# Cross attention's weights and first context loaded and split during the stage before it; waits by tile in the mix; sums in front of copies

## The diff under test

`CrossEarly` holds the buffers of cross attention's weights, first context, mask, first query bias and first x. They now have memory of their own. The loads are issued by the first stage, which also splits them: ScalarE makes the hi parts (and scales the weights in place), GpSimd the lo parts, two of 14 pieces a sequence. TensorE forms the value bias product after the first stage's last output, and the first x is read back once the first sequence is stored. In cross attention the waits and steps for these loads and splits are gone, the first sequence's values come in slots 3 to 15 instead of 11 to 23, and the first part of a mix waits for probability chunk 2 alone, with chunk 3 waited for at part 3. ScalarE's squares and VectorE's sums of squares stand ahead of the copies in their slots. The second buffer for normalised rows is now `xb`.

```diff
+            early.loads(sp)
             for i in range(B):
                 if i + 3 < B:
                     sp.wait_ge(s.z_made, i + 2)
                     load(i + 3)
                 s.store_x(sp, i)
+                if i == 2:
+                    sp.wait_ge(s.xo_stored, 16 * 2)
+                    early.load_x0(sp, s.x_out)
+            early.all_loaded(sp)
...
                 pool.tensor_tensor(r[:], ss[:], k.neg_half[:, 0:ST], ALU.pow).then_inc(r_ready, 1)
+                for n in range(2 * i, min(2 * i + 2, len(early.order))):
+                    early.lo(pool, n)
...
                 finish(i)
+            early.bias_product(pe, scps)
...
                     decay(i + 1)
+                for n in range(2 * i, min(2 * i + 2, len(early.order))):
+                    early.hi(act, n)
...
             decayed_out(0)
+            early.bias_rows(dve)
...
             s.norm_dve(dve, B - 1)
+            early.bias_out(dve, scps)
...
+        self.order = [("c", 0), ("c", 1), ("k", 0), ("q", 0), ("c", 2), ("c", 3), ("v", 0), ("q", 1), ("o", 0), ("o", 1),
+                      ("o", 2), ("o", 3), ("q", 2), ("q", 3)]
...
+    def loads(self, sp):
+        a, N = self.a, self.N
+        rows = {"k": a["wk"].rearrange("(c p) n -> p c n", p=P), "v": a["wv"].rearrange("(c p) n -> p c n", p=P),
+                "q": a["wq"].rearrange("(c p) n -> p c n", p=P), "o": a["wo"].rearrange("(c p) n -> p c n", p=P),
+                "c": one(a["ctxT"], 0).rearrange("(c p) e -> p c e", p=P)}
+        for what in self.order:
+            _, (x, y), t_ = self.pieces[what]
+            sp.dma_start(t_[:, x, y], rows[what[0]][:, x, y]).then_inc(self.loaded[what], 16)
+            if what == ("k", 0):
+                sp.dma_start(self.bk_s[:], a["bk"].partition_broadcast(P)).then_inc(self.small_loaded, 16)
+                sp.dma_start(self.bv_c[:], a["bv"]).then_inc(self.small_loaded, 16)
+                sp.dma_start(self.nw[:, 0:1], a["qn"]).then_inc(self.small_loaded, 16)
+                sp.dma_start(self.nw[:, 1:2], a["kn"]).then_inc(self.small_loaded, 16)
+        sp.dma_start(self.bq_c[:], a["bq"][0:N].partition_broadcast(P)).then_inc(self.bq_loaded, 16)
+        sp.dma_start(self.mask[:], a["mask"][0:P, :]).then_inc(self.mask_loaded, 16)
...
+    def load_x0(self, sp, x_out):
+        sp.dma_start(self.x0[:], one(x_out, 0)).then_inc(self.x0_loaded, 16)
+
+    def hi(self, act, n):
+        what = self.order[n]
+        t_, (x, y), w = self.pieces[what]
+        act.wait_ge(self.loaded[what], 16)
+        if what[0] == "c":
+            act.copy(t_[0][:, x, y], w[:, x, y]).then_inc(self.hi_made, 1)
+        else:
+            act.activation(t_[0][:, x, y], w[:, x, y], ACT.Copy, scale=self.WSCALE)
+            act.activation(w[:, x, y], w[:, x, y], ACT.Copy, scale=self.WSCALE).then_inc(self.hi_made, 1)
+
+    def lo(self, pool, n):
+        what = self.order[n]
+        t_, (x, y), w = self.pieces[what]
+        pool.wait_ge(self.hi_made, n + 1)
+        for part in range(2):
+            z = (slice(part, part + 1), y) if what[0] != "o" else (slice(x.start + 2 * part, x.start + 2 * part + 2), y)
+            last = pool.tensor_tensor(t_[1][:, z[0], z[1]], w[:, z[0], z[1]], t_[0][:, z[0], z[1]], ALU.subtract)
+        last.then_inc(self.lo_made, 1)
+
+    def bias_rows(self, dve):
+        dve.wait_ge(self.small_loaded, 16 * 4)
+        dve.scalar_tensor_tensor(self.qk_w[:], self.nw[:, 0:1], float(self.HD) ** -0.5, self.nw[:, 1:2], ALU.mult, ALU.mult)
+        dve.tensor_copy(self.bv_b[:], self.bv_c[:].unsqueeze(2).to_broadcast([P, self.NKV, P])).then_inc(self.bv_ready, 1)
+
+    def bias_product(self, pe, bank):
+        pe.wait_ge(self.bv_ready, 1)
+        pe.wait_ge(self.hi_made, self.order.index(("o", 3)) + 1)
+        for h in range(self.NH):
+            last = pe.matmul(bank[:, 0:D], self.bv_b[:, h // (self.NH // self.NKV), :], self.wo_in[:, h, :], start=h == 0,
+                             stop=h == self.NH - 1)
+        last.then_inc(self.bias_ps, 1)
+
+    def bias_out(self, dve, bank):
+        dve.wait_ge(self.bias_ps, 1)
+        dve.tensor_scalar(self.vbias[:], bank[:, 0:D], 1.0 / self.WSCALE, None, ALU.mult).then_inc(self.vbias_ready, 1)
...
-                v_at[w + 11] = (i, w)
+                v_at[w + 3] = (i, w)
...
             def mix(i, m, x):
+                for j in range(DJ, SLOTS):
+                    if x == part_of[G * j]:
+                        pe.wait_ge(t_dve, d_count[t_index["probs", (i, 2 * m + 1, j)]])
                 if x == 0:
-                    pe.wait_ge(t_dve, d_count[t_index["probs", (i, 2 * m + 1, SLOTS - 1)]])
                     if pair(i, m) >= 2:
                         pe.wait_ge(of_ready, pair(i, m) - 1)
                 if m == 0:
...
-    xin = [s.xb, s.xr]
+    xin = [early.x0, s.xr]
...
             for t in slots:
                 i, h = divmod(t - BND, PERIOD)
+                if t in raw_at:
+                    squares(raw_at[t])
                 if t in probs_at:
                     probs_hi(*probs_at[t])
...
-                if t in raw_at:
-                    squares(raw_at[t])
...
                     raw_rows(raw_at[t])
+                if t in sum_at:
+                    sum_squares(sum_at[t])
                 if t in probs_at:
...
-                if t in sum_at:
-                    sum_squares(sum_at[t])
```

More of the change, by code:

```diff
@@ L200, in norm_pool, with gla_stage @@
         pool.tensor_tensor(self.rstd[:], self.ve[:], self.k.neg_half[:, 0:ST], ALU.pow).then_inc(self.rstd_ready, 1)
-def gla_stage(k, x_in, x_out, wq, wk, wv, wo, norm_w):
+def gla_stage(k, x_in, x_out, early, wq, wk, wv, wo, norm_w):
     nc, ps, ident = k.nc, k.ps, k.ident
@@ L522, in _, with __init__, sb, sem @@
             s.norm_dve(dve, B - 1)
+            early.bias_out(dve, scps)
     s.close()
-def cross_stage(k, x_in, x_out, ctxT_in, mask_in, wq, bq, wk, bk, wv, bv, wo, qn, kn):
+    early.staging.close()
+class CrossEarly:
+    WSCALE = 64.0
+    def __init__(self, k, ctxT_in, mask_in, wq, bq, wk, bk, wv, bv, wo, qn, kn):
+        self.k, self.ctx, self.staging, self.sems = k, ExitStack(), ExitStack(), []
+        NH, NKV, HD, E = 16, 4, 128, ctxT_in.shape[2]
+        N = NKV * HD
+        self.N, self.NH, self.NKV, self.HD = N, NH, NKV, HD
+        self.chunks = [(c, min(BANK, E - c)) for c in range(0, E, BANK)]
+        self.a = dict(ctxT=ctxT_in, mask=mask_in, wq=wq, bq=bq, wk=wk, bk=bk, wv=wv, bv=bv, wo=wo, qn=qn, kn=kn)
+        self.x0 = self.sb("x0", [P, ST, D])
+        self.wq_p, self.wk_p, self.wv_p = ([self.sb(f"{name}_{part}", [P, DC, n], F16) for part in ("hi", "lo")]
+                                           for name, n in (("wq", NH * HD), ("wk", N), ("wv", N)))
+        self.wo_p = [self.sb(f"wo_{part}", [P, NH, D], F16) for part in ("hi", "lo")]
+        self.ctx_p = [self.sb(f"ctx_{part}", [P, DC, E], F16) for part in ("hi", "lo")]
+        self.mask = self.sb("mask", [P, E])
+        self.bq_c, self.bk_s, self.vbias = self.sb("bq", [P, N]), self.sb("bk", [P, N]), self.sb("vbias", [P, D])
+        self.bv_c, self.nw, self.qk_w = self.sb("bv", [P, NKV]), self.sb("nw", [P, 2]), self.sb("qk_w", [P, 1])
+        self.wq_in = self.sb("wq_in", [P, DC, NH * HD], at=self.staging)
+        self.wk_in, self.wv_in = (self.sb(f"{n}_in", [P, DC, N], at=self.staging) for n in ("wk", "wv"))
+        self.wo_in = self.sb("wo_in", [P, NH, D], at=self.staging)
+        self.c0_in = self.sb("c0_in", [P, DC, E], at=self.staging)
+        self.bv_b = self.sb("bv_b", [P, NKV, P], at=self.staging)
+        group = [slice(g * N, (g + 1) * N) for g in range(NKV)]
+        quarter = [slice(NH // 4 * x, NH // 4 * (x + 1)) for x in range(4)]
+        whole = slice(None)
+        self.pieces = {("c", c): (self.ctx_p, (whole, slice(e0, e0 + w)), self.c0_in) for c, (e0, w) in enumerate(self.chunks)}
+        self.pieces["k", 0], self.pieces["v", 0] = (self.wk_p, (whole, whole), self.wk_in), (self.wv_p, (whole, whole), self.wv_in)
+        for g in range(NKV):
+            self.pieces["q", g] = (self.wq_p, (whole, group[g]), self.wq_in)
+            self.pieces["o", g] = (self.wo_p, (quarter[g], whole), self.wo_in)
+        self.order = [("c", 0), ("c", 1), ("k", 0), ("q", 0), ("c", 2), ("c", 3), ("v", 0), ("q", 1), ("o", 0), ("o", 1),
+                      ("o", 2), ("o", 3), ("q", 2), ("q", 3)]
+        self.loaded = {what: self.sem(f"loaded_{what[0]}{what[1]}") for what in self.order}
+        self.hi_made, self.lo_made, self.small_loaded, self.x0_loaded, self.mask_loaded, self.bq_loaded = (
+            self.sem(n) for n in ("hi_made", "lo_made", "small_loaded", "x0_loaded", "mask_loaded", "bq_loaded"))
+        self.bv_ready, self.bias_ps, self.vbias_ready = (self.sem(n) for n in ("bv_ready", "bias_ps", "vbias_ready"))
+    def sb(self, name, shape, dt=F32, at=None):
+        return (at or self.ctx).enter_context(self.k.nc.sbuf_tensor(f"cross_{name}_sb", shape, dt, side="right"))
```

(106 more changed lines are left out.)

18 lines of the change are left out of this document (removed).

## The computation

```python
def gla(x, Wq, Wk, Wv, Wo, norm_w):            # stage 1, gated linear attention, 2 heads of 128, chunks of 64
    q, f, v = silu(x @ Wq.T), sigmoid(x @ Wk.T), x @ Wv.T
    log_f = log(sigmoid(f))
    o = chunked_gla(q, v, log_f)               # S_t = diag(f_t) S_(t-1) + outer(1 - f_t, v_t); o_t = q_t @ S_t
    return layernorm(x + rmsnorm(o, norm_w) @ Wo.T)

def cross(x, ctx, mask, ...):                  # stage 2, 16 query heads and 4 key/value heads of 128
    q = rmsnorm(x @ Wq + bq) * qn_w            # 256 rows
    k = rmsnorm(ctx @ Wk + bk) * kn_w          # 1601 rows a sequence
    v = ctx @ Wv + bv
    p = softmax(q @ k.T / sqrt(128) + mask)
    return layernorm(x + (p @ v) @ Wo)
```

## The kernel as it stood

| what | measured |
|---|---|
| time, median of 3 | 3273.78 us |
| the profiled execution's own time | 3280.93 us |
| its span | 3279.2 us |
| TensorE busy, whole span | 2883.2 us (88%) |
| VectorE, ScalarE, GpSimd busy, whole span | 2264.7, 1812.3, 1867.9 us |
| 100:120 us (first stage): busy TensorE, VectorE, ScalarE, GpSimd of 20 us | 17.83, 11.87, 13.63, 1.39 |
| 160:180 us (cross attention begins) | 6.65, 5.92, 4.05, 0.00 |
| 180:200 us (keys) | 14.16, 16.05, 12.30, 17.58 |
| 220:240 us (values) | 16.50, 12.10, 7.43, 6.90 |
| 1500:1600 us (cross attention, steady): of 100 us | 96.81, 74.71, 60.23, 74.94 |
| GpSimd subtraction to float16, 128x1024 | 2.14 us |
| ScalarE copy of a context chunk to float16, 128x1024 | 1.04 us |

### Its profile

How to read it: one execution, slowest core, us unless ns; L and a number is a source line. 1 busy time by engine, 2 the same in 40 slices (tenths; PEclk the granted TensorE clock), 3 DMA queues, 4 the chain that set the end, 5 groups by cost and what they waited for, 6 DMA issues and landing times. The chain is left out here.

```text
span 3279.2 us, 65100 instructions
## 1 busy us (share of the span) xinstructions
PE 2883.2 (88%) x21844; PEld 2019.7 (62%) x21844; DVE 2264.7 (69%) x6594; ACT 1812.3 (55%) x4159; POOL 1867.9 (57%) x1779
## 2 busy tenths in 40 slices
PE   7779989989989989989989989959589899978979
PEld 6636756756756756756756756736266666655666
DVE  4567767767767767767767767736688888875656
ACT  5446546546546546546546545534277677755544
POOL 0057667667667667667657756710356556547720
PEclk8899999999999999999999999979899999999979
DMA  1136626526526527627526526520344544435510
GB/s 42 34 106 123 108 47 129 107 48 129 104 48 130 104 45 133 104 46 134 100 46 134 101 45 116 96 56 30 104 74 82 85 85 82 82 80 197 169 63 27
DMA packets 794454, 293.14 MB, mean 89 GB/s; under 512 B 721024, under 2 KB 768648, under 8 KB 793868
## 3 DMA queue, kind: packets, MB, share of 16 engines
q1 hardware_dynamic: 794126, 288.98, 43.3%
HBM read 100.13 MB, written 12.58 MB: 34 GB/s over the span
## 5 line engine op out<-in xcount | busy, mean ns | idle before, releaser
L984 PE MATMUL ps<-cross_pT_sb,cross_v_sb 128*128 128x256 f16 (+1 forms) x4992 | 711.6, 273 | 52.7 <-DVE cross_pT_sb L1240 52.6
L1108 ACT ACTIVATE cross_sc_sb<-cross_sc_sb,cross_nmx_sb 128x1024 f32<-128x1024 f32 (+1 forms) x512 | 493.5, 964 | 204.3 <-DVE cross_nmx_sb L1265 202.0
L984 PEld LDWEIGHTS ps<-cross_pT_sb,cross_v_sb 128*128 128x128 f16 (+1 forms) x4992 | 471.6, 98 | 182.3 <-DVE cross_pT_sb L1240 66.5
L830 POOL TENSOR_TENSOR cross_stage_sb<-cross_sc_sb,cross_stage_sb 128x1024 f16<-128x1024 f32 x256 | 546.0, 2133 | 20.6
L828 POOL CAST cross_stage_sb<-cross_sc_sb 128x1024 f16<-128x1024 f32 x256 | 265.6, 1038 | 416.8 <-ACT cross_sc_sb L1108 415.6
L1260 DVE CUSTOM_DVE_ANT_0 cross_sc_sb<-ps,cross_mask_sb,cross_nm_sb 128x512 f32<-128x512 f32 (+1 forms) x768 | 452.1, 589 | 64.9 <-PE ps L948 63.8
L1240 DVE TENSOR_TENSOR cross_pT_sb<-ps,cross_pT_sb 128x512 f16<-128x512 f32 (+1 forms) x512 | 249.2, 487 | 160.7 <-ACT cross_pT_sb L1091 160.7
L948 PE MATMUL ps<-cross_kT_lo_sb,cross_qT_hi_sb 128*128 128x512 f16 (+1 forms) x1024 | 341.9, 334 | 0.0
L948 PE MATMUL ps<-cross_kT_hi_sb,cross_qT_hi_sb 128*128 128x512 f16 (+1 forms) x1024 | 340.3, 334 | 1.2 <-DVE cross_nm_sb L1260 1.2
L948 PE MATMUL ps<-cross_kT_hi_sb,cross_qT_lo_sb 128*128 128x512 f16 (+1 forms) x1024 | 340.8, 333 | 0.0
L1091 ACT CAST cross_pT_sb<-ps 128x512 f16<-128x512 f32 (+1 forms) x512 | 212.9, 416 | 165.4 <-PE ps L957 165.3
(11 more groups left out here) (417 smaller groups left out, 7359.8 us busy)
## 6 DMA issues: line engine op xcount, KB each, us to landing
cross_bq_sb<-x_bq SPq DMA_DIRECT2D x64, 256.0 KB, 3.6
memory_c_in_sb<-ctxT SPq DMA_DIRECT2D x8, 1601.0 KB, 6.8
cross_mask_sb<-mask SPq DMA_DIRECT2D x48, 256.0 KB, 3.0
memory_v_in_sb<-ctx SPq DMA_DIRECT2D x8, 1536.0 KB
cross_c_in_sb<-ctxT SPq DMA_DIRECT2D x21, 512.0 KB, 5.4
cross_pT_sb<-cross_stage_sb SPq DMA_TRANSPOSE x512, 3.2
rows<-gla_xo_sb SPq DMA_DIRECT2D x8, 256.0 KB, 2.1
cross_v_sb<-x_wq SPq DMA_DIRECT2D x4, 512.0 KB, 8.7
```

The lines of the kernel that those rows point to most:

```text
L830: pool.tensor_tensor(lo, p, hi, ALU.subtract).then_inc(split_lo, 1)
L984: last = pe.matmul(ps[:, OB[m % 2], 0:2 * P], v[vv][0:rows[e], e, g * HD:(g + 1) * HD], pT(m % 2, pp, e)[0:rows[e]].rearrange("p g s -> p ...
L1108: act.activation(piece, piece, ACT.Exp, bias=nmx[:, n % 3:n % 3 + 1], scale=-1.0, accum_out=sums[:, n, part:part + 1]).then_inc(exp_done i ...
```

## Timing with the edit

New time over old: 0.9634, so faster.

| | before | after |
|---|---|---|
| time, median | 3274.2 us (4 runs, 3271.48 to 3277.26) | 3154.0 us (4 runs, 3149.52 to 3160.22) |
| ratio to before | | 0.9634, 95% interval 0.9612 to 0.9655 |
| span of the profiled execution | 3279.2 us | 3155.7 us |

The kernel became 120 us faster, where 3226 us and at the least 3204 us had been forecast.

The account below looks back on a forecast made before the run. TensorE was taken to set the pace in cross attention's steady part, busy 96.8 of 100 us. Terms -40 -10 -10 +7 +3 = -50 gave 3224 us; the forecast was 3226 us, between 3204 and 3254.

Parts of the forecast that it names:

- its three gains: Cross attention: -40 us at the mix, -10 at the border of the stages, about -10 from earlier values and fewer bias steps.
- The mix wait: First step of each mix in cross attention, waiting for the last probability tile: most of 52.7 us vanishes, counted as -40.
- The discount: Within the -40 us at the mix: squares and sums ahead of copies may give some back at the sequences' borders.
- Sums and squares in front: Cross attention, at the borders of the sequences: squares and sums ahead of copies may cost some time, inside the -40 us.
- Early loading, forecast -10 in all (-20 +7 +3): Stage border -10 us, earlier values and fewer bias steps -10, first stage's passes +7, bias products after its end +3.
- What the first stage paid: First stage: ScalarE's added passes slightly too long, GpSimd's subtractions can hold up the normalisation, 1 us a sequence: +7 us.
- The copy that was to be late: First stage: up to four 1.04 us ScalarE passes a sequence precede the copy, slightly exceeding its 3.5 us idle time.
- The bias products: After the first stage's last output: sixteen products at 0.50 us, where 9.9 us were idle anyway, +3 us.
- Both waits at the border: Border of the stages: TensorE's waits for x (9.9 us) and its split (10.8 us) shrink to about 10 in all, -10.
- 10 forecast: First sequence of cross attention: values move to slots 3-15 under the keys and 8 bias steps leave, about -10 us.
- The strongest case for slower: Squares in front stall ScalarE, the mix stall returns, GpSimd's passes delay the first stage: +30 against -20, 3284 us; slower 0.04.

## Afterwards

### Why the forecast fell short

The forecast was 3226 us, with 3204 to 3254 us as its range; the time was 3154.0 us. The direction was right, and so was the part named as the largest, but its three gains were too small, and the order of squares and sums, counted only as a loss, was a gain.

**Main cause.** The first part of each mix (the product of probabilities and values) no longer waits for the last probability tile: with this alone in the old kernel the time fell from 3274.8 to 3209.2 us, 66 of the 120 us, and TensorE's idle time before the mix from 52.7 to 5.5 us. Moving VectorE's sums of squares ahead of its copies is the second cause: with them put back alone the changed kernel took 3210.1 instead of 3154.0 us. Early loading is the third: alone it brought 3249.4 us, 25 us less.

**The mix wait, forecast -40, measured -66.** The forecast took the 52.7 us of idle time before the mix, 0.41 us for each of 128 pairs, and held back 12.7 us for what squares and sums in front might cost at the borders of the sequences. The mechanism was right and the term mis-sized twice. The idle column's 52.7 us was taken as the most that could be had. TensorE's products overlap: a wait also exposes the tail of the product before it. From start to start a stalled mix came 0.58 us after the last score product, a free one 0.04 us: 0.54 us, where its idle column shows 0.39. There were 114 such waits and not 128, and with the mix waits moved alone 8 were left. The 47.1 us of idle time that went, and 0.15 us of broken overlap for each of 106 waits, make an estimate of 63 us. The stretch from the first bias addition to the last residual became 69.3 us shorter (1886.9 to 1817.6). The page "Perfetto Trace Analysis" of the Trainium skill, section "Tensor Engine Instruction (MATMUL, LD_WEIGHTS)", says that a matmul's end is estimated by the profiler and not observed; by that rule, shown busy time is no floor, and this trace agrees: all but 18 of 12395 products showed 20.0 us less busy time in that stretch once the waits were gone (1748.36 to 1728.39). The discount was the second error, as the part it was for brought a gain (below). Nor did the wait return elsewhere: no other idle time of TensorE grew by more than 1 us with the mix waits moved alone.

**Sums and squares in front, forecast as a loss inside the -40, measured -36.** This step had the wrong sign. The forecast was made from the steady part, in which 3.1 us of each 100 us were idle before the mix; the borders between the sequences stood in none of its terms but this discount. There, and at the first keys, TensorE stood before the turns of keys and queries, 67.1 us in all, waiting for GpSimd. In one key of such a border, with both moves taken back from the changed kernel, GpSimd waited 3.47 us for VectorE's sum, which stood in VectorE's queue behind a value copy that waited 2.19 us for ScalarE; with the moves in, the same key's turn had no wait. With both moves taken back the changed kernel took 3190.4 us against 3154.0. The feared cost does exist, but it belongs to ScalarE's squares alone: with only the squares put back the kernel took 3143.3 us, 11 us less than the change as made. Their wait for VectorE does hold up ScalarE, as the forecast's slower case had said (225 us of idle time before the squares, 77 us with them put back). The cost was smaller than what the sums brought, 47 us where the squares stay behind (3190.4 to 3143.3).

**Early loading, forecast -10 in all (-20 +7 +3), measured -25.** What the first stage paid, forecast as 7 us, is known only as 3.8 to 8.3 us: its last output ended at 156.4 us, against 152.7 in the trace of the kernel before and 148.1 in two others that have the old first stage. The copy that was to be late was: TensorE's idle time before the state updates rose from 1.2 to 4.5 us over five sequences, and VectorE's wait for the normalisation's root from 4.1 to 11.3 us; how much of the latter reached TensorE isn't shown. The bias products took 8.26 us, as forecast, and ended 1.5 us before the transposes of x. Both waits at the border, 9.9 and 10.8 us, went down to 1.5 and 1.4 us, and not to 10 us. Cross attention's first product came 6.5 us earlier than in the trace of the kernel before, and 2.7 and 3.0 us earlier than in the two others; the terms gave no gain there. From there on, with early loading alone, its first product 7.2 us earlier (167.28) and the first bias addition 19.4 us, the keys and values between them took 12.2 us less, against 10 forecast, and 4.9 us more came after it. How the rest of the 25 us is shared out at the border stays open, as the first stage varies by 4.6 us between traces of the same code.

**The strongest case for slower** was that squares in front hold up ScalarE, the mix wait returns in full, and the first stage pays 3 us in each of seven sequences. ScalarE was held up, as said. But the mix's wait was 4.7 us with the squares in front and 4.6 us without, and the first stage's last output came 8.3 us later at most.

**What stays open.** The three parts alone add up to 111 us of the 120. The order's two moves together are worth 20 us in the old kernel and 36 us in the new one; from the first turn of x to the first bias addition the old one took 9.1 us longer with them (98.5 to 107.6 us), and the new one 3.7 us less (76.3 to 72.6). In the old one the splits of the weights share VectorE's queue there, but that they are the reason is not shown.

### What to carry to other kernels

Price a wait of a pipelined TensorE from start to start, against the same pair of instructions where nothing waits; the idle column leaves out the overlap that the wait breaks (here 0.54 us against 0.39, in the one stall measured), and count the waits (114, where 128 were assumed). In an engine's queue, put first the step whose result another engine's chain still needs, and leave behind it the copy that waits for others anyway; but a step whose own input comes late (here the squares) is to stay behind work that is ready. Ask the trace for the idle time of the bounding engine over the whole stage, by line, before taking one steady stretch for all of it: 67 of 176 us of TensorE's idle time in cross attention stood at the first keys and at the borders of the sequences (7.0 us from 385 to 485 us, none from 261 to 385).

### What the runs showed of the hardware

TensorE's shown busy time isn't fixed by its work: a stretch with nearly the same work took 1748.4 us of it with the mix waits (12395 products) and 1728.4 us without (12377), at a granted clock of 0.99 in both. A product of 128x65 is shown 0.19 us long and followed by the next after 0.03 us. The old first stage, unchanged, ended at 152.7 us in one trace and at 148.1 us in two others, at granted clocks of 0.90, 0.93 and 0.94 over the first 150 us.
